# Attention kernel on Trainium2: order of the first key and value projections, of the key bias row, and of the low-part passes

### What does this kernel compute?

```python
k = (ctx @ Wk + bk)          # ctx 1500x256, Wk 256x512: 4 key heads of 128
v = (ctx @ Wv + bv)          # Wv 256x512
k = rmsnorm(k, kn_w)         # per token and head
scores = q @ k.T * scale     # q: 56 tokens x 16 heads
```

### Which lines change?

Loads, casts and subtractions of the weights go by row half first (keys, values of half 0, then keys, values of half 1) instead of keys first. The bias row is loaded ahead of the context and its product stands ahead of all others; the dummy products ahead of it fall from 10 to 5. In `project`, the four passes that need only the context's high part come first, and the wait for the low part stands behind them. On VectorE the last weight subtraction goes ahead of the first bias addition.

```diff
-WARM = 10
+WARM = 5
...
-                kv, c = divmod(n, KC)
+                c, kv = divmod(n, 2)
...
@@ scalar
-            for c in range(KC):
-                act.dma_start(ctx_raw[:, 0, c], a["ctxT"][:, 0, c]).then_inc(ctx0_in[c], 16)
             act.dma_start(bk_row[:1, :], a["L0_bk"]).then_inc(bk_in, 16)
+            first_context(0)
+            first_context(1)
             act.dma_start(ident[:, :], a["ident"]).then_inc(id_in, 16)
             weights_high(0)
-            for c in range(KC):
-                act.wait_ge(ctx0_in[c], 16)
-                act.copy(chi[:, 0, c], ctx_raw[:, 0, c]).then_inc(c_hi, 1)
+            first_context_high(0)
             weights_high(1)
-            weights_high(2)
             act.wait_ge(bk_spread, 1)
             act.copy(bk[:CH, :], ps[4][:CH, :]).then_inc(bk_ready, 1)
+            first_context_high(1)
+            weights_high(2)
             weights_high(3)
             ctx_high(1)
@@ tensor, project
-                    pe.wait_ge(c_lo, PIECES.index(c) + 2)
+                    pe.wait_ge(c_hi, PIECES.index(c) + 2)
                 if c >= 2:
                     pe.wait_ge((k_biased, v_copied)[kv], c - 1)
-                for kc in range(KC):
-                    for m, (t, w) in enumerate(THREE(chi, clo, whi, wlo)):
-                        mm = pe.matmul(...)
+                passes = [(kc, m) for kc in range(KC) for m in range(3)]
+                for n, (kc, m) in enumerate(sorted(passes, key=lambda e: e[1] == 2)):
+                    t, w = THREE(chi, clo, whi, wlo)[m]
+                    if c in PIECES and m == 2 and kc == 0:
+                        pe.wait_ge(c_lo, PIECES.index(c) + 2)
+                    mm = pe.matmul(...)
@@ tensor, start
             keep_clock(WARM, 7, ones[:, :])
-            for kv in range(2):
-                for kc in range(KC):
+            pe.wait_ge(bk_in, 16)
+            pe.matmul(ps[4][:CH, :], ones[:1, :CH], bk_row[:1, :], start=True, stop=True).then_inc(bk_spread, 1)
+            keep_clock(1, 7, ones[:, :])
+            for kc in range(KC):
+                for kv in range(2):
                     for m, (t, w) in enumerate(THREE(chi, clo, whi, wlo)):
-                        pe.wait_ge((w_hi, w_lo, w_hi)[m], KC * kv + kc + 1)
+                        pe.wait_ge((w_hi, w_lo, w_hi)[m], 2 * kc + kv + 1)
...
-                    if kv == 0 and kc == 0:
+                    if kc == 0 and kv == 1:
                         keep_clock(1, 7, ones[:, :])
-                        pe.wait_ge(bk_in, 16)
-                        pe.matmul(ps[4][:CH, :], ones[:1, :CH], bk_row[:1, :], start=True, stop=True).then_inc(bk_spread, 1)
-                    elif kv == 0:
-                        keep_clock(2, 7, ones[:, :])
@@ vector
             weights_low(0)
+            first_context_low(0)
             weights_low(1)
+            first_context_low(1)
...
             weights_low(2)
+            weights_low(3)
             dve.wait_ge(bk_ready, 1)
             bias_keys(0)
-            weights_low(3)
             bias_keys(1)
             ctx_low(1)
```

More of the change, by code:

```diff
@@ L511, in weights_high, with first_context, first_context_high @@
                 act.copy(whi[:, c, cols], w_raw[:, c, cols]).then_inc(w_hi, 1)
-            for c in range(KC):
+            def first_context(c):
                 act.dma_start(ctx_raw[:, 0, c], a["ctxT"][:, 0, c]).then_inc(ctx0_in[c], 16)
+            def first_context_high(c):
+                act.wait_ge(ctx0_in[c], 16)
+                act.copy(chi[:, 0, c], ctx_raw[:, 0, c]).then_inc(c_hi, 1)
             act.dma_start(bk_row[:1, :], a["L0_bk"]).then_inc(bk_in, 16)
+            first_context(0)
+            first_context(1)
             act.dma_start(ident[:, :], a["ident"]).then_inc(id_in, 16)
             weights_high(0)
-            for c in range(KC):
-                act.wait_ge(ctx0_in[c], 16)
-                act.copy(chi[:, 0, c], ctx_raw[:, 0, c]).then_inc(c_hi, 1)
+            first_context_high(0)
             weights_high(1)
-            weights_high(2)
             act.wait_ge(bk_spread, 1)
             act.copy(bk[:CH, :], ps[4][:CH, :]).then_inc(bk_ready, 1)
+            first_context_high(1)
+            weights_high(2)
             weights_high(3)
@@ L714, in project @@
                 if c and c in PIECES:
-                    pe.wait_ge(c_lo, PIECES.index(c) + 2)
+                    pe.wait_ge(c_hi, PIECES.index(c) + 2)
                 if c >= 2:
                     pe.wait_ge((k_biased, v_copied)[kv], c - 1)
-                for kc in range(KC):
-                    for m, (t, w) in enumerate(THREE(chi, clo, whi, wlo)):
-                        mm = pe.matmul(ps[2 * kv + c % 2][:CH, :], t[:, c // PC, kc, c % PC * CH:(c % PC + 1) * CH],
-                                       w[:, kc, kv * NKV * HD:(kv + 1) * NKV * HD],
-                                       start=kc == 0 and m == 0, stop=kc == KC - 1 and m == 2)
+                passes = [(kc, m) for kc in range(KC) for m in range(3)]
[3 more added lines that the diff above has]
+                        pe.wait_ge(c_lo, PIECES.index(c) + 2)
+                    mm = pe.matmul(ps[2 * kv + c % 2][:CH, :], t[:, c // PC, kc, c % PC * CH:(c % PC + 1) * CH],
+                                   w[:, kc, kv * NKV * HD:(kv + 1) * NKV * HD], start=n == 0, stop=n == len(passes) - 1)
                 mm.then_inc((k_done, v_done)[kv], 1)
@@ L1167, in _, with first_context_low @@
             dve.memset(ones[:, :], 1.0).then_inc(ones_set, 1)
-            weights_low(0)
-            for c in range(KC):
+            def first_context_low(c):
                 dve.wait_ge(c_hi, c + 1)
                 dve.tensor_tensor(clo[:, 0, c], ctx_raw[:, 0, c], chi[:, 0, c].bitcast(F32), ALU.subtract).then_inc(c_lo, 1)
+            weights_low(0)
+            first_context_low(0)
             weights_low(1)
+            first_context_low(1)
             def keys_low(c):
```

### What did one profiled run look like?

The page is one execution under the profiler, slowest core; times in us unless marked ns, Lnnn a source line. Parts: engine busy times, 40 slices in busy tenths (PEclk is TensorE's granted clock), DMA queues, the critical chain, the costliest instruction groups (busy, mean ns, idle before and its releaser), DMA issues.

```text
span 177.0 us, 3925 instructions; the slowest of 8 cores (176.7 to 177.0 us)
## 1 busy us (share of the span) xinstructions
PE 172.5 (97%) x1600; PEld 137.4 (78%) x1600; DVE 119.5 (68%) x337; ACT 91.9 (52%) x145; POOL 39.9 (23%) x45
## 2 busy tenths in 40 slices
PE   7999999999999999999999999999999999999994
PEld 7788876487877798998999987888788864337993
DVE  0486887789999996849863176865788467796000
ACT  3473565378984699590972425643698700102220
POOL 0007987738850090000400020001000002000000
PEclk9999999999999999999999999999999999999999
DMA  5999999600000593989828999939200079600000
GB/s 158 210 293 329 337 340 223 173 5 2 4 0 0 143 287 99 238 223 311 263 56 228 259 283 306 273 116 220 49 4 4 7 220 265 194 0 0 4 0 17
DMA packets 14387, 27.19 MB, mean 154 GB/s; under 512 B 767, under 2 KB 11441, under 8 KB 13346
## 3 DMA queue, kind: packets, MB, share of 16 engines
q1 hardware_dynamic: 13866, 26.59, 52.8%
q10 hardware_dynamic: 504, 0.35, 1.0%
HBM read 26.88 MB, written 0.06 MB: 152 GB/s over the span
## 4 chain that ended last, share of the span: by engine, by line
PE 91%; DVE 4%; ACT 2%; issue 2%
PE psum L720 15%; PE psum L823 11%; PE psum L1108 6%; PE psum L834 6%; PE psum L1082 6%; PE psum L770 6%; PE psum L1006 6%; PE psum L902 5%; PE psum L916 5%; PE psum L702 5%; PE psum L784 3%; PE psum L732 3%; PE psum L1020 3%; PE psum L853 2%; PE psum L743 2%
## 5 line engine op out<-in xcount | busy, mean ns | idle before, releaser
L474 POOL TENSOR_TENSOR k_r<-k_var,minus_half 125x4 f32<-125x4 f32 x12 | 14.1, 1174 | 19.2 <-DVE k_var L1209 19.1
L720 PE MATMUL psum<-w_hi,ctx_hi 128*125 128x512 f32 x40 | 16.7, 418 | 0.0
L770 PE MATMUL psum<-kT_hi_lo,qT_hi 128*112 128x500 f32 x48 | 16.5, 401 | 0.2
L1253 DVE CUSTOM_DVE_ANT_0 probs<-psum,mask 112x500 f32<-112x500 f32 x24 | 15.7, 674 | 0.4 <-issue 0.4
L720 PE MATMUL psum<-w_hi,ctx_lo 128*125 128x512 f32 x40 | 15.8, 395 | 0.0
L720 PE MATMUL psum<-w_lo,ctx_hi 128*125 128x512 f32 x40 | 15.8, 394 | 0.0
L823 PE MATMUL psum<-probsT,v 125*128 125x224 f32 x64 | 14.3, 357 | 0.0
L559 ACT ACTIVATE k_sq<-k_tok 125x512 f32<-125x512 f32 x12 | 7.6, 633 | 12.2 <-DVE k_tok L1190 12.1
L591 ACT ACTIVATE probs<-probs,s_neg_max 112x1500 f32<-112x1500 f32 x8 | 12.3, 1546 | 2.3 <-DVE s_neg_max L1258 2.3
L489 POOL TENSOR_SCALAR f_w_raw<-f_w_raw,w_scale 128x2048 f32<-128x2048 f32 x3 | 6.7, 2234 | 30.3 <-DVE w_scale L1183 30.3
L597 ACT COPY probsT<-psum 125x448 f32<-125x448 f32 x13 | 6.6, 533 | 13.2 <-PE psum L834 13.2
(11 more groups left out here) (250 smaller groups left out, 402.8 us busy)
## 6 DMA issues: line engine op xcount, KB each, us to landing
e_w<-in_e_w SPq DMA_DIRECT2D x5, 1024.0 KB, 9.2
e_w<-in_e_w SPq DMA_DIRECT2D x6, 768.0 KB, 13.0
wq<-in_L_Wq SPq DMA_DIRECT2D x1, 2048.0 KB, 15.2
wo<-in_L_Wo SPq DMA_DIRECT2D x4, 512.0 KB, 7.4
e_b<-in_e_b SPq DMA_DIRECT2D x2, 748.0 KB, 8.0
e_w<-in_e_w SPq DMA_DIRECT2D x2, 640.0 KB, 12.3
ctx_raw<-in_ctxT SPq DMA_DIRECT2D x5, 250.0 KB, 8.6
w_raw<-in_w_kv SPq DMA_DIRECT2D x4, 256.0 KB, 5.9
```

What stands on the lines that cost most here:

```text
L474: pool.tensor_tensor(r, kvar[:, c % SLOTS, :], mhalf[:CH, 0:NKV], ALU.pow).then_inc(kr_ready, 1)
L720: mm = pe.matmul(ps[2 * kv + c % 2][:CH, :], t[:, c // PC, kc, c % PC * CH:(c % PC + 1) * CH], w[:, kc, kv * NKV * HD:(kv + 1) * NKV * HD] ...
L770: mm = pe.matmul(ps[m % 3][:TT, 0:SB], qq[:, 2 * u:2 * u + 2, :].rearrange("p h s -> p (h s)"), kT[:, u // 2, part, n * SB:(n + 1) * SB], ...
L1253: dve.tensor_tensor_reduce(out=probs[:TT, u % 4, n * SB:(n + 1) * SB], in0=ps[m % 3][:TT, 0:SB], in1=mask[:TT, n * SB:(n + 1) * SB], scale ...
```

### How fast was the old version?

| what | value |
|---|---|
| median of 3 runs | 179.82 us |
| the profiled execution's own time | 178.84 us |
| its span, slowest core | 177.0 us (cores 176.7 to 177.0) |
| TensorE busy | 172.5 us, 97% of the span |
| VectorE, ScalarE, GpSimd busy | 119.5, 91.9, 39.9 us |
| TensorE in the chain that ended last | 91% |
| granted TensorE clock | 0.999 to 1.0 on all cores |

### What was predicted before the run?

TensorE was taken to bound the kernel where the change acts; its 1.2 us gain would go into idling before a first transpose 0.1 to 0.2 us later, in sum +0.15 us on 179.82, so 180.0 us (179.2 to 180.9).

### Did it help?

Run time went up by 1.5%.

The changed kernel takes 182.36 us (median of 6 runs, 181.50 to 182.51) against 179.57 us for the kernel before beside it (179.31 to 180.08). The ratio is 1.0146, with a 95% interval of 1.0122 to 1.0171: slower, where no change was forecast.

The account below looks back on a forecast made before the run.

Parts of the forecast that it names:

- The first product still starts near 5.7 us.: Head of TensorE's work: with five dummies gone and the bias product moved ahead, the first product keeps its start near 5.7 us.
- take the place: Ahead of the first product: five dummies, about 2.3 us, go; the bias product, 1.05 us to twice that, replaces them.
- TensorE through chunks 0 and 1 near 12.1 us, held by the fourth weight block: Last twelve products: fourth block lands at 9.6 us, low part near 11.0; TensorE finishes 1.2 us earlier than 13.37 us.
- First bias addition near 10.9 us, transpose near 15.9, TensorE idle for what it had gained: Scaling chain: last weight subtraction delays the addition from 10.02 us; transpose 0.1 to 0.2 us later, TensorE idles 1 us.
- From there its order is full and the shift stays.: From the first transpose on: TensorE's order is full, so the transpose's delay stays to the end, +0.15 us in sum.
- The rival: Start: bias row late, TensorE idles before its rate rises, six products take 1.4 us longer, 181.2 us; no chance of its own.
- The 0.28 given to slower: Whole kernel: chance 0.28 of slower by over 0.3%, against 0.5 within 0.3% and 0.22 faster by over 0.3%.

### Why was the prediction wrong?

The main cause of the measured 1.0146 is the load order: with the bias row loaded ahead of the context, half the cores cast the first context half at 6.8 to 7.0 us instead of 4.4 to 5.1 us, TensorE stands idle for it, and runs its first products at half rate. The second cause is the bias product itself: it reads one row of 128, and in its place among the dummies it did not bring TensorE to the full rate as products on 128 rows did. Four kernels with all else of the change in place show how the two combine (ratio to the kernel before). In three of them a stand-in of about the same length took the place of the bias product: four products of 128 columns on a tile of ones, on one row or on all 128:

| | one-row product ahead | 128 rows in its place |
|---|---|---|
| bias row loaded first | 1.0146 (the change) | 1.0148 |
| context loaded first, no wait for the row | 1.0086 | 0.9993 |

With 128 rows, the load order is worth 1.5%; with the context on time, the single row is worth 0.9%. They don't add up because the time is that of the slowest core. A core that waits for its context can be at half rate either way, and so curing the row alone freed only the cores with an early context (176.5 to 177.2 us) and did not measurably move the metric. Moving only the load of the row ahead, in the kernel before, cost 2.5% by itself (1.0248, interval 1.0220 to 1.0277), on a chip where some cores had a lowered granted clock; its slowest traced core made the first transpose at 19.57 us, as late as the changed kernel's slowest (19.54).

Point by point:

- **"The first product still starts near 5.7 us."** This is the step that failed first. It started at 5.93 us on four cores and at 7.3 to 7.6 on the other four. I gave the delay of the context behind the row's load no price, and no reason for leaving it out. Its issue takes 0.5 us of the queue ahead of the context (the context is issued at 1.29 us instead of 0.74), and the first half was then cast at 4.9 to 7.0 us instead of 4.4 to 5.1. In the other three kernels with the row first (ten dummies; 128 rows; only the load moved) it was cast at 4.7 to 7.5 us; in the six kernels with the context first, the one before among them, never after 5.3 us. That half a microsecond at issue can become more than two at the cast is measured (6.76 us against 4.43 on one core). Why is not shown; the weight blocks getting in between would be one explanation. The Trainium skill, DMA: Bandwidth & Descriptors, section "Issuing engines are not separate DMA queues", says that loads issued by different engines run on the same 16 DMA engines and interleave; the 0.99 share of busy DMA from 6 to 8 us on the slowest core agrees with that, but does not tell why the context was late: on the same core of the kernel before the share was 0.98.
- **Five dummies and the bias product "take the place" of ten dummies.** I equated them by length, some 4.6 us of a busy TensorE either way. The lengths were right (3.49 to 5.5 us for the row product), the effect was not. In the kernel before, four of the ten dummies put on one row, with equal length and no load touched, took it from full rate at 5.0 to 6.2 us to full rate after 10.2 us at the earliest, at a ratio of 1.0201 (on the chip with the lowered clock).
- **TensorE through chunks 0 and 1 near 12.1 us, held by the fourth weight block.** On the slowest core it was 15.9 us, since the first twelve products took 5.45 us. With both causes removed the next projection began at 11.8 to 12.4 us, near the forecast, but not for the forecast reason: no trace shows TensorE waiting for the fourth block. It waited once, 0.3 to 0.4 us on four cores near 7 us, for the cast of the second, and otherwise ran its products one after another. That the time came out there is luck.
- **First bias addition near 10.9 us, transpose near 15.9, TensorE idle for what it had gained.** In the changed kernel 11.9 to 14.6 and 16.8 to 19.5 us. With both causes removed 10.4 to 11.0 and 15.4 to 15.95 us, with TensorE idle for some 0.65 us before the transpose, and a ratio of 0.9993. So the reordering by row half, the later bias addition and the low passes last are worth nothing measurable together, as forecast: they bring TensorE earlier to a wait for the chain of VectorE, ScalarE and GpSimd.
- **"From there its order is full and the shift stays."** Held: the first transpose came 3.55 us later on the slowest core and the span grew by 3.4.
- **The rival: the row lands late and a group of six takes 1.4 us longer, 181.2 us.** The kind of mechanism was right, the load was the wrong one. The row was there when TensorE wanted it at 3.49 us; what came late was the context behind it, and on the three slowest cores two groups of six ran at half rate. On the other four cores the first products ran slow without any wait for data, which the rival did not have. With the context first and ten dummies it was the row that came late, by up to 2.65 us of idle TensorE. The 0.28 given to slower was too little for a start in which every product waits for a load.

Two things stay open: what delays the context behind the row's load, and the real bias product with the context first and no wait for the row, which can't be run, since it needs the row.

### What carries over to other kernels?

At the head of a kernel price a change in the order of loads by when each lands on the slowest core, not by its bytes: look at the cast or wait behind every load on all cores, and ask what the engine does if the next one is 2 us later. A product that fills TensorE until the data is there should be a full one; here those that read a single row kept it busy and left it slow. And before bringing an engine forward, find the next wait on its path: here TensorE's microsecond went into waiting for the scaled keys of chunk 0.

### What did the runs show of the hardware?

- TensorE's rate depends on what its products read, not only on whether it is busy: with the context on time and 2.06 us of one-row products among the dummies, the products of 512 columns came every 0.43 us until 8.6 to 10.3 us, with 128 rows in the same place every 0.23 us from 5.0 to 7.1 us.
- The granted clock in the profile's rows has two readings for the lower level (0.43 us for 512 columns, 1.2 GHz). Before TensorE had reached the full rate, as in the changed kernel until 8.6 to 13 us, it read 1.00. Where TensorE had reached it and lost it again, it read 0.50: with only the row's load moved ahead, from 8 to 11 us on the core that had been idle for 2.57 us. The spacing of equal products shows both.
- An idle TensorE ahead of the first product can cost more than the idle time. With only the row's load moved ahead, behind ten dummies on 128 rows, a core idle for 2.57 us made its first pairs of products in 1.06 to 1.09 us each, and three cores idle for 1.06 to 1.39 us made theirs in 0.63 to 0.71. With the one-row bias product in between, in the changed kernel with ten dummies, idle times of 0.63 and 1.10 us were followed by pairs of 1.05 us too. The Trainium skill, TensorE: Matmul & The Clock Gate, section "HAM oscillation — how this bites in real kernels", tells of a wait for DMA between bursts that puts TensorE back to the low rate; the core with 2.57 us agrees in kind.
- The first context half was cast at times 2.1 to 2.9 us apart on the eight cores of one execution when it was the second load of its queue (four kernels); as the first load the cores were within 0.9 us (six kernels).
